# A waiting list cut in half, an edge load in two portions, and five small moves in a two-layer graph kernel

## The chip, the cores and the metric

The kernel runs on the 8 cores of one Trainium2 chip. Each core computes one of the 8 batch elements from its own copy of the program; nothing is exchanged between cores. The metric is device time in microseconds (us) of the slowest core, as the median of several runs.

## The reference

Each batch element has 1024 nodes with 256 features, `x`. `adj` is a 1024 x 1024 matrix of zeros and ones, the same for all cores.

```python
# first layer: attention over the edges, 8 heads of 32
q, k, v = (split_heads(x @ W.T + b) for each of Wq, Wk, Wv)
scores = q @ k.T / sqrt(32);  scores[adj == 0] = -inf
out = softmax(scores) @ v                     # heads joined to 256 features
x = layernorm(x + out @ Wo.T + bo)
# second layer: a sum over edges
mi, mj = x @ Wi.T, x @ Wj.T                   # W = [Wi, Wj]
out = deg[:, None] * (mi + b) + adj @ mj      # deg: edges of a node
x = layernorm(x + out)
```

## The kernel before

The first layer is cut into 64 **units**. A unit is one head and one tile of 128 queries against all 1024 keys. Eight units (4 heads x 2 query tiles) are an **octet**; two octets cover a **pair** of query tiles with all 8 heads. There are 8 octets and 4 pairs.

All engines walk the same list of **steps** u = 0 to 75 (`STEPS`), each with its own program in its own order. In step u:

- TensorE (PE) makes the scores of unit u (`score`, L1038), turns the probabilities of unit u - 3 so that keys lie on partitions (`turn`, two halves of up to four 128 x 128 transposes, L1025), and in every second step multiplies two key tiles of an octet with the values (`multiply`, L1014, result in the bank `pv`). At the end of a step `use_misc` does the work listed for that step: the projection by Wo (`project_out`, L906, steps `WO_STEPS` of a pair), the turning of the normed rows (`turn_x1`, L916), the products of the second layer (`second_layer`, L926), the turning of the softmax's reciprocals (`turn_recip`, L934).
- VectorE (DVE) adds the mask to the scores of unit u - 1 and writes them out of the score bank (L759, `lowered`), copies the second half of a turned unit into `probsT` (L784), and does the small work: scaling of an octet's result (`attnT`, L778, `ATTN_STEP`), adding the projection to the rows (`add_attention`, L702, `ADD_STEP`), statistics (L708, `STAT_STEPS`), the norm (`normalise`, L721, `NORM_STEPS`), the low part of the messages (L728) and the node's own product (`own`, L734, `OWN_STEPS`).
- ScalarE (ACT) takes exponentials (L624), copies the first half of a turned unit (L609) and, for the units in `ACT_BOTH`, the second half as well (L613).
- GpSimd (POOL) prepares the reciprocals (L447, L454, L459), the power for the norm (`deviation`, L465), and in steps 33 to 62 puts together the last two of eight key tiles, which for units 24 to 55 come by DMA instead of TensorE: SyncE (SP) issues a DMA transpose per unit (`cross`, L380) and four copies per four units (`bring_together`, L391), and POOL's `join` (L490, L493) writes them into `probsT`. A `multiply` of the last two key tiles waits for `joined`.

PE turns into three banks of PSUM. `placed` gives each use of a bank its place in a rotation by a rough count of turns (`HOLD`); at run time PE waits for the semaphore of the bank's last user.

Three places of the order matter here. First, the q and k of all heads are laid out in `q_stack` and `k_stack` by DMAs that SP and POOL share: of each head's four late query copies POOL issues two, the low parts (`POOL_LATE`), from `attnT`, and SP two, the high parts, from `w_sb` (L329). `attnT` is later overwritten by the scaled result of octet 0, so DVE waits before that:

```python
if o == 0:
    for h in range(HG):
        wait_stacked(dve, 1, h)   # SP's and POOL's copies of group 1
        wait_late(dve, 1, h)      # SP's and POOL's late query copies
nc.vector.tensor_tensor(attnT[...], pv[:, 0:2 * P], recipT[:, :], ALU.mult)
```

Second, the second layer needs the transposed `adj` as eight tiles of edges of 512 KB. They overwrite `q_stack[0]` (tiles 0 to 3) and `k_stack[0]` (tiles 4 to 7), and POOL issues them as DMAs in step 58 (L529), after the last landing that `join` needs. POOL's list for the steps behind it has the joins of units 52 and 53 (step 61), the reciprocals of octet 6 (step 62), the joins of units 54 and 55 (step 62), and from step 65 the work for the last two pairs.

Third, at the end, PE gathers the messages over the edges tile by tile (`gather_from`, L1047): tile 0 in step 67, tiles 1 and 2 behind the steps, tiles 3 to 7 last of all.

Of the kernel before, what the change touches and what calls it, by code (L numbers as in the profile page):

```python
# [21 lines left out]
NT = N // P  # L22
# [10 lines left out]
OCT = 2 * HG  # L33
PAIRS = NT // 2
UNITS = H * NT
# [6 lines left out]
XBAR_FROM, XBAR_END = 24, 56  # L42
PE_TILES, LONG_RING = NT - 2, 5
BEHIND = 4
EDGE_STEP, JOIN_STEPS, VALUES_STEP, EDGES_STEP = 9, (9, 10), 18, 58
BANKS = 3
# [3 lines left out]

ACT_BOTH = (0, 1, 3, 16, 25, 28, 31, 32, 36, 40, 41, 42, 44, 47, 48, 55, 56, 57, 59, 60, 62, 63)

# [15 lines left out]
POOL_STACKS = (1, 3, 5, 7)  # L68
POOL_LATE = (1, 3)
# [5 lines left out]

WO_STEPS, ADD_STEP, STAT_STEPS, AGGR_STEP, EPS_STEP, NORM_STEPS, X1T_STEP = (29, 29), 29, (30, 31), 32, 34, (36, 36), 37
MLP_STEPS, HIGH_STEPS, LOW_STEPS, OWN_STEPS = ((39, 39), (41, 42)), (40, 42), (40, 42), (41, 42)

# [28 lines left out]

HOLD = {"head1": 1, "turn": 1, "piece": 1, "v": 3, "q": 3, "recip": 2, "wo": 5, "x1T": 2, "mlp": 5}

# [30 lines left out]
def gnn_layers(nc, x, xT, adj, adjT, ident_in, wqk, bqk, wvT, bv, woT, bo, wijT, bias, out):  # L140

    with ExitStack() as ctx:
# [196 lines left out]
        def wait_late(eng, g, h):  # L339
            eng.wait_ge(sp_late[g][h], (STACKS - len(POOL_LATE)) * 16)  # L340
            eng.wait_ge(pool_late[g][h], len(POOL_LATE) * 16)
# [69 lines left out]
        def _(pool):  # L411
# [96 lines left out]
            for u in range(VALUES_STEP, STEPS):  # L508
# [11 lines left out]
                if 0 <= u - VALUES_STEP < 4 * G:  # L520
                    order_values(u - VALUES_STEP)
                if u == EDGES_STEP:

                    pool.wait_ge(scored, UNITS - OCT)

                    n = (XBAR_END - XBAR_FROM) // 4 - 1
                    pool.wait_ge(paired_in[n % 2], 64 * (n // 2 + 1))
                    for t in range(NT):
                        pool.dma_start(edges[t], adjT[t * P:(t + 1) * P, :]).then_inc(edges_in[t], 16)  # L529
# [130 lines left out]
        def _(dve):  # L660
# [88 lines left out]
            for u in range(STEPS):  # L749
# [19 lines left out]
                if at == 0 and 0 <= o < OCTETS:  # L769
                    dve.wait_ge(pv_made, OCT * (o + 1))  # L770
                    dve.wait_ge(recipT_kept, o + 1)
                    if o // 2 >= 2:
                        dve.wait_ge(wo_made, o // 2 - 1)
                    if o == 0:
                        for h in range(HG):
                            wait_stacked(dve, 1, h)
                            wait_late(dve, 1, h)
                    nc.vector.tensor_tensor(attnT[:, o // 2 % 2, o % 2, :], pv[:, 0:2 * P], recipT[:, :], ALU.mult).then_inc(attn_made, 1)  # L778
                t = u - LAG
# [378 lines left out]
```

## Time and profile before

| | |
|---|---|
| median of 3 runs | 205.58 us (205.52 to 205.82) |
| the profiled execution | 205.87 us |
| span of its slowest core (core 0) | 203.8 us |
| spans of the eight cores | 199.4 to 203.8 us |
| PE busy, share of the span | 190.5 us, 93% |
| DVE, ACT, POOL busy | 140.0, 145.3, 84.0 us |

The span is the time from a core's first to its last instruction; what the metric holds beyond it (2.07 us in the profiled execution) lies outside of the trace. All times in rows are from the start of a core's span. An engine's idle time ahead of an instruction stands in brackets with what ended it.

### The profile page before, as it was taken

How to read it: one execution, taken by the hardware profiler on the slowest of the kernel's cores; microseconds unless marked ns; L12 is line 12 of the kernel's file. 1: busy time of each engine (PE TensorE's matmuls, PEld its weight loads, DVE VectorE, ACT ScalarE, POOL GpSimd, SP SyncE). 2: the span in 40 equal slices, each digit the busy share in tenths (PEclk: the TensorE clock that was granted, in tenths of full speed). 3: DMA queues.
4: the chain of work that ended last, by engine and by line, in shares of the span. 5: the costliest groups of instructions: out<-in, count | busy, mean ns of one | idle time of the engine just before them, and what ended most of it. 6: DMA issues, size and time to landing. Idle time of an engine off the chain costs nothing.

```text
span 203.8 us, 4256 instructions; the slowest of 8 cores (199.4 to 203.8 us)
## 1 busy us (share of the span) xinstructions
PE 190.5 (93%) x1532; PEld 143.3 (70%) x1532; DVE 140.0 (69%) x291; ACT 145.3 (71%) x279; POOL 84.0 (41%) x139
## 2 busy tenths in 40 slices
PE   8799999999997999999997999999999969999990
PEld 8665997966774776766675776557777747699980
DVE  0046867798969798799894758999776741161584
ACT  2146787898994999979995699889779873201452
POOL 1327273929300089016436406654550992512000
PEclk9999999999999999999999999999999999999999
DMA  5789899988799403557669884657555499000023
GB/s 80 217 123 238 183 189 202 230 234 200 137 209 253 136 0 68 64 116 124 100 126 126 88 156 105 126 107 116 123 98 81 156 329 343 0 0 5 0 95 111
DMA packets 35108, 27.48 MB, mean 135 GB/s; under 512 B 20048, under 2 KB 29648, under 8 KB 34960
## 3 DMA queue, kind: packets, MB, share of 16 engines
q1 hardware_dynamic: 30192, 16.20, 38.1%
q0 software_dynamic: 4032, 10.10, 22.4%
q10 hardware_dynamic: 864, 0.92, 1.8%
q8 instruction: 12, 0.20, 0.5%
q14 instruction: 8, 0.07, 0.1%
HBM read 12.52 MB, written 1.05 MB: 67 GB/s over the span
## 4 chain that ended last, share of the span: by engine, by line
PE 33%; issue 31%; POOL 19%; DVE 7%; DMA 5%; ACT 1%; SPq 1%; POOLq 0%; DVEq 0%
PE bank L1025 6%; POOL probsT L493 5%; PE bank L879 4%; POOL probsT L490 4%; PE scores L1047 4%; PE bank L891 4%; PE bank L926 3%; PE pv L1014 3%; DMA wqk_sb<-wqk_dram 3%; PE scores L1038 3%; PE pv L879 3%; DMA k_parts<-xT_sb 2%; POOL wv_sb L500 2%; POOL deg_bias L473 2%; DVE stats L834 1%
## 5 line engine op out<-in xcount | busy, mean ns | idle before, releaser
L759 DVE CUSTOM_DVE_ANT_0 ring<-scores,mask 128x1024 f32<-128x1024 f32 x56 | 67.6, 1212 | 3.0 <-PE scores L1038 2.7
L624 ACT ACTIVATE ring<-ring,low 128x1024 f32<-128x1024 f32 x56 | 64.3, 1148 | 5.5 <-DVE low L759 5.4
L1025 PE MATMUL bank<-ident,ring 128*128 128x128 f32 x396 | 62.7, 277 | 1.9 <-DVE probsT L784 1.0
L1025 PEld LDWEIGHTS bank<-ident,ring 128*128 128x128 f32 x396 | 46.4, 140 | 20.9 <-issue 11.2
L1038 PE MATMUL scores<-k_stack,q_stack 128*128 128x512 f32 x128 | 59.3, 476 | 0.5 <-DVE low L759 0.5
L609 ACT ACTIVATE probsT<-bank 128x512 f32<-128x512 f32 (+1 forms) x64 | 34.5, 539 | 11.7 <-PE bank L1025 10.1
L784 DVE COPY probsT<-bank 128x512 f32<-128x512 f32 (+1 forms) x42 | 26.2, 624 | 9.7 <-PE bank L1025 9.4
L1014 PE MATMUL pv<-probsT,v_rows 128*32 128x256 f32 x448 | 29.8, 385 | 0.1
L1038 PEld LDWEIGHTS scores<-k_stack,q_stack 128*128 128x128 f32 x128 | 23.7, 190 | 2.0 <-DVE low L759 1.5
L1014 PEld LDWEIGHTS pv<-probsT,v_rows 128*32 128x32 f32 x448 | 12.0, 109 | 12.0 <-issue 6.6
L493 POOL COPY probsT<-k_parts 128x512 uint16<-128x512 uint16 x16 | 11.4, 773 | 12.5 <-DMA k_parts<-xT_sb 12.5
L490 POOL COPY probsT<-k_parts 128x1024 uint16<-128x1024 uint16 x8 | 10.7, 1361 | 14.1 <-DMA k_parts<-xT_sb 14.1
L926 PE MATMUL bank<-w_sb,x1T 128*128 128x256 f32 x64 | 15.5, 382 | 0.0
L926 PEld LDWEIGHTS bank<-w_sb,x1T 128*128 128x128 f32 x64 | 11.8, 190 | 2.0 <-issue 0.4
L613 ACT ACTIVATE probsT<-bank 128x384 f32<-128x384 f32 (+1 forms) x22 | 11.9, 539 | 1.4 <-PE bank L1025 1.0
L454 POOL TENSOR_TENSOR guard<-sums,recip 128x8 f32<-128x8 f32 x8 | 1.7, 208 | 26.7 <-DVE recip L793 26.7
L578 ACT ACTIVATE parts<-bank 128x256 fp32r<-128x256 f32 x8 | 3.1, 383 | 11.8 <-PE bank L926 11.8
L879 PE MATMUL bank<-xT_sb,wqk_sb 128*128 128x256 f32 (+1 forms) x32 | 10.0, 445 | 1.2 <-DMA wqk_sb<-wqk_dram 1.2
L778 DVE TENSOR_TENSOR attnT<-pv,recipT 128x256 f32<-128x256 f32 x8 | 3.4, 422 | 10.9 <-PE pv L1014 9.0
L624 ACT ACTIVATION_READ_ACCUMULATOR ring<-ring,low 128x1 f32 x56 | 10.8, 193 | 0.0
L728 DVE TENSOR_TENSOR parts<-bank,parts 128x256 fp32r<-128x256 f32 x8 | 3.4, 422 | 10.3 <-ACT parts L578 10.3
L759 DVE CUSTOM_DVE_ANT_0 wqk_sb<-scores,mask 128x1024 f32<-128x1024 f32 x8 | 9.7, 1207 | 0.1
(107 smaller groups left out, 276.2 us busy)
## 6 DMA issues: line engine op xcount, KB each, us to landing
k_parts<-xT_sb SPq DMA_DIRECT2D x32, 128.0 KB, 3.2
q_stack<-adjT_dram POOLq DMA_DIRECT2D x4, 512.0 KB, 7.0
k_stack<-adjT_dram POOLq DMA_DIRECT2D x4, 512.0 KB, 10.5
mask<-adj_dram POOLq DMA_DIRECT2D x6, 256.0 KB, 8.4
k_stack<-k_parts SPq DMA_DIRECT2D x8, 128.0 KB, 3.9
k_stack<-k_parts POOLq DMA_DIRECT2D x8, 128.0 KB, 3.5
rows<-x_dram SPq DMA_DIRECT2D x1, 1024.0 KB, 11.7
xT_sb<-xT_dram SPq DMA_DIRECT2D x3, 256.0 KB, 6.9
```

The lines of the kernel that those rows point to most:

```text
L490: pool.tensor_copy(to.rearrange("p u k (n b) -> p b u (k n)", b=2), halves.rearrange("p b u k n -> p b u (k n)")).then_inc(joined, 1)
L493: copy = pool.tensor_copy(to.rearrange("p k u (n b) -> p b u k n", b=2)[:, b], halves[:, b])
L609: nc.scalar.activation(turned_place(t, 0), turned_tiles(bank, t), ACT.Copy).then_inc(turned_kept[bank], 1)
L613: nc.scalar.activation(turned_place(t, 1), turned_tiles(bank, t), ACT.Copy).then_inc(turned_kept[bank], 1)
L624: act.activation(ring_of(e), ring_of(e), ACT.Exp, bias=low[:, e:e + 1], scale=-1.0, accum_out=sums[:, e // OCT % 2, e % OCT:e % OCT + 1]). ...
L759: nc.vector.tensor_tensor_reduce(ring_of(e), scores[:, e % 2, :], mask[:, query_tile(e), :], -SCALE, 3e38, ALU.add, ALU.min, low[:, e:e + ...
L784: nc.vector.tensor_copy(turned_place(t, 1), turned_tiles(bank, t)).then_inc(turned_kept[bank], 1)
L879: mm = nc.tensor.matmul(bank[:, 0:end - first].rearrange("p (i n) -> p i n", n=QUARTER), wqk_sb[:, g, "kq".index(kind), c, :], xT_sb[:, qu ...
L926: mm = nc.tensor.matmul(mlp_banks[t][:, cols], x1T[:, t // 2 % 2, c, t % 2 * P:(t % 2 + 1) * P], w_sb[:, c, cols], start=(c == 0), stop=(c ...
L1014: mm = nc.tensor.matmul(pv[h * DH:(h + 1) * DH, 0:2 * P], values(o, k)[:, h * DH:(h + 1) * DH], turned_of(o, h, k), start=(k == 0), stop=( ...
L1025: mm = nc.tensor.transpose(banks[bank][:, c * P:(c + 1) * P], ring_of(t)[:, k * P:(k + 1) * P], ident[:, :])
L1038: mm = nc.tensor.matmul(scores[:, u % 2, j * HALF:(j + 1) * HALF], q_stack[g][:, h, q * P:(q + 1) * P], k_stack[g][:, h, j * HALF:(j + 1) ...
```

## The change

- Ahead of the scaling of octet 0, DVE waits for POOL's copies of group 1 alone, and no longer for SP's.
- POOL issues edge tiles 0 to 3 in step 58 and tiles 4 to 7 in step 62, behind that step's join.
- The projection's first half moves from step 29 of a pair to step 28; the addition on DVE from 29 to 30; the statistics from 30 and 31 to both in 31; the norm of the pair's first tile from 36 to 35; own products from 41 and 42 to 40 and 43.
- ACT copies the second halves of 20 units instead of 22: units 31, 41, 47 and 63 go to DVE, units 20 and 52 come to ACT.
- The planner counts one turn more for the bank of the last late query projection (`HOLD`, q).

```diff
-EDGE_STEP, JOIN_STEPS, VALUES_STEP, EDGES_STEP = 9, (9, 10), 18, 58
+EDGE_STEP, JOIN_STEPS, VALUES_STEP, EDGES_STEPS = 9, (9, 10), 18, (58, 62)
...
-ACT_BOTH = (0, 1, 3, 16, 25, 28, 31, 32, 36, 40, 41, 42, 44, 47, 48, 55, 56, 57, 59, 60, 62, 63)
+ACT_BOTH = (0, 1, 3, 16, 20, 25, 28, 32, 36, 40, 42, 44, 48, 52, 55, 56, 57, 59, 60, 62)
...
-WO_STEPS, ADD_STEP, STAT_STEPS, AGGR_STEP, EPS_STEP, NORM_STEPS, X1T_STEP = (29, 29), 29, (30, 31), 32, 34, (36, 36), 37
-MLP_STEPS, HIGH_STEPS, LOW_STEPS, OWN_STEPS = ((39, 39), (41, 42)), (40, 42), (40, 42), (41, 42)
+WO_STEPS, ADD_STEP, STAT_STEPS, AGGR_STEP, EPS_STEP, NORM_STEPS, X1T_STEP = (28, 29), 30, (31, 31), 32, 34, (35, 36), 37
+MLP_STEPS, HIGH_STEPS, LOW_STEPS, OWN_STEPS = ((39, 39), (41, 42)), (40, 42), (40, 42), (40, 43)
...
-HOLD = {"head1": 1, "turn": 1, "piece": 1, "v": 3, "q": 3, "recip": 2, "wo": 5, "x1T": 2, "mlp": 5}
+HOLD = {"head1": 1, "turn": 1, "piece": 1, "v": 3, "q": 4, "recip": 2, "wo": 5, "x1T": 2, "mlp": 5}
...
-                if u == EDGES_STEP:
-
-                    pool.wait_ge(scored, UNITS - OCT)
-
-                    n = (XBAR_END - XBAR_FROM) // 4 - 1
-                    pool.wait_ge(paired_in[n % 2], 64 * (n // 2 + 1))
-                    for t in range(NT):
+                if u in EDGES_STEPS:
+                    if u == EDGES_STEPS[0]:
+
+                        pool.wait_ge(scored, UNITS - OCT)
+
+                        n = (XBAR_END - XBAR_FROM) // 4 - 1
+                        pool.wait_ge(paired_in[n % 2], 64 * (n // 2 + 1))
+                    for t in range(4) if u == EDGES_STEPS[0] else range(4, NT):
                         pool.dma_start(edges[t], adjT[t * P:(t + 1) * P, :]).then_inc(edges_in[t], 16)
...
                         for h in range(HG):
-                            wait_stacked(dve, 1, h)
-                            wait_late(dve, 1, h)
+                            dve.wait_ge(pool_stacked[1][h], len(POOL_STACKS) * 16)
+                            dve.wait_ge(pool_late[1][h], len(POOL_LATE) * 16)
```

## Rows read from the trace of the kernel before

**Rows 1.** Span of one core, with its mean granted clock of TensorE.

```profile
core 7: 203.8 us, clock 0.985
```

**Rows 2.** Waits of PE, core 0: total us, times, longest.

```profile
PE pv L1014 <- POOL probsT L493: 1.3, 1, 1.3
...
PE bank L1025 <- DVE probsT L784: 1.0, 1, 1.0
...
PE bank L934 <- POOL recip_cols L459: 0.8, 1, 0.8
PE pv L1014 <- POOL probsT L490: 0.8, 1, 0.8
PE scores L1038 <- DVE low L759: 0.5, 1, 0.5
```

**Rows 3.** Stretches of core 0: length, busy time by engine, clock, DMA.

```profile
111.00:133.00 22.00, 21.25 (x169) 14.81 (x165) 17.38 (x34) 18.04 (x37) 9.57 (x12) 1.00 0.70 119
133.00:158.00 25.00, 24.98 (x216) 17.96 (x215) 19.80 (x40) 21.50 (x43) 9.77 (x14) 1.00 0.59 106
158.00:166.50 8.50, 6.91 (x63) 4.81 (x65) 5.74 (x13) 7.41 (x14) 8.41 (x14) 1.00 0.72 220
166.50:198.50 32.00, 31.92 (x270) 27.57 (x258) 13.77 (x45) 9.75 (x20) 7.99 (x10) 1.00 0.24 87
```

**Rows 4.** Timeline about DVE's wait, core 0: start, length, instruction, idle.

```profile
45.92 3.42 POOL L329 DMA_DIRECT2D q_stack<-attnT  x7
...
58.58 0.36 ACT L599 ACTIVATE recipT<-bank 128x256 f32<-128x256 f32 x1
...
61.05 0.42 DVE L778 TENSOR_TENSOR attnT<-pv,recipT 128x256 f32<-128x256 f32 x1 [1.92 <-DMA q_stack<-w_sb]
```

**Rows 5.** Line L329, the late query copies of both queues.

```profile
DMA to landing us min/median/max: 2.1/3.9/8.9
```

**Rows 6.** Stretches of cores 0, 1, 7 in that order, columns as in rows 3.

```profile
58.00:64.00 6.00, 4.52 (x34) 3.10 (x27) 4.08 (x8) 3.88 (x8) 0.00 (x0) 1.00 1.02 233
...
58.00:64.00 6.00, 5.97 (x53) 4.54 (x51) 5.64 (x11) 5.04 (x12) 0.00 (x0) 1.00 0.92 215
...
162.00:172.00 10.00, 8.79 (x83) 6.26 (x84) 1.85 (x8) 4.01 (x8) 5.11 (x8) 0.83 0.84 245
```

**Rows 7.** Timeline of POOL and PE about the edge loads, core 0.

```profile
158.01 2.26 POOL L529 DMA_DIRECT2D q_stack<-adjT_dram  x4 [5.68 <-DMA k_parts<-xT_sb]
...
160.26 2.12 POOL L529 DMA_DIRECT2D k_stack<-adjT_dram  x4
...
164.51 1.34 POOL L490 COPY probsT<-k_parts 128x1024 uint16<-128x1024 uint16 x1
...
165.91 1.07 PE L1014 MATMUL pv<-probsT,wv_sb 128*32 128x256 f32 x16 [0.78 <-POOL probsT L490]
...
189.14 2.08 PE L1047 MATMUL scores<-parts,k_stack 128*128 128x256 f32 x16
```

**Rows 8.** Line L529, the edge loads.

```profile
DMA to landing us min/median/max: 5.9/9.0/11.6
```

**Rows 9.** Groups of instructions: busy, mean ns, idle before them.

```profile
L702 DVE TENSOR_TENSOR rows<-bank,rows 128x512 f32<-128x512 f32 x4 | 2.8, 691 | 5.6 <-PE bank L906 5.6
...
L784 DVE COPY probsT<-bank 128x512 f32<-128x512 f32 (+1 forms) x42 | 26.2, 624 | 9.7 <-PE bank L1025 9.4
```

**Rows 10.** Timeline, core 0: the addition of the second pair.

```profile
122.97 0.69 DVE L702 TENSOR_TENSOR rows<-bank,rows 128x512 f32<-128x512 f32 x1 [2.76 <-PE bank L906]
```

**Rows 11.** Timeline, core 0: joins, power and scores about the first norm.

```profile
95.47 2.82 POOL L493 COPY probsT<-k_parts 128x512 uint16<-128x512 uint16 x4 [1.10 <-DMA k_parts<-xT_sb]
...
97.26 1.22 DVE L759 CUSTOM_DVE_ANT_0 ring<-scores,mask 128x1024 f32<-128x1024 f32 x1
...
98.22 0.73 POOL L465 TENSOR_TENSOR rstd<-var_eps,neg_half 128x2 f32<-128x2 f32 x1
```

**Rows 12.** Line L695 on DVE, the masks: ns min, median, max.

```profile
L695 DVE TENSOR_SCALAR mask<-mask x6: 417/418/1246, 51.9 to 126.8; 128x1024 bf16<-128x1024 bf16 x6
```

## The prediction, made before the change was run

> **What bounds the kernel now.** I read the spans of the cores first, then PE's share of the span, then PE's own waits, then the stretches, and only then the timeline about each wait. PE is busy for 190.5 of 203.8 us on core 0. The reader is to see in the stretches that this is no average over good and bad parts: in the 25 us to 158 and in the 32 us to 198.5 PE has no free time at all (24.98 and 31.92 us busy), while in the 22 us to 133 it lacks 0.75 and in the 8.5 us to 166.5 it lacks 1.59 [rows 3]. PE works through its list in order and nothing shortens its work here, so what the change is worth is the PE waits that it takes away less those that it makes. The list of PE's waits has few large ones [rows 2]: 1.3 us for a join in the middle, 1.0 and 0.5 us for DVE, 0.8 and 0.8 us for POOL. The 1.0 and 0.5 lie about 62 us, behind DVE's wait; the two of 0.8 lie about 165 us, behind the edge loads. DVE, ACT and POOL matter only where PE waits for them.
>
> The cores differ. Core 1 has no wait at 62 us: PE is busy for 5.97 us there, on core 0 for 4.52 [rows 6]. Core 7 is as slow as core 0 with a mean clock of 0.985 [rows 1], and the drop is in one place, the 10 us to 172, granted at 0.83 [rows 6]. So the slowest core must be asked twice.
>
> **Part 1, DVE's wait.** DVE idled 1.92 us for SP's copies before it scaled octet 0, at 61.05, so it was ready at 59.13 [rows 4]. What is late next? POOL issued the last of its copies by 45.92 + 3.42 = 49.34, and with the longest landing of that line, 8.9 us, they are in at 58.24 [rows 4, 5]; ACT's copy of the reciprocals ends at 58.58 + 0.36 = 58.94 [rows 4]. Both are ahead of 59.13, so no other wait takes the place, and the write is into `attnT`, which SP's copies don't read. Behind the waiting instruction DVE holds the copy and the score of the next unit, and PE waits for both, with the 1.0 and 0.5 us of rows 2. The gain is bounded by PE's busy time on cores 1 and 0, 5.97 - 4.52 = 1.45, and by DVE's 1.92. I take the middle: **-1.7**.
>
> **Part 2, edges.** POOL waited until 158.01 for the last landing, then issued eight loads in 2.26 + 2.12 us, and only then, from 162.38, joined units 52 and 53, made the reciprocals, and joined 54 and 55 from 164.51 to 165.85; PE's product started at 165.91 behind it [rows 7]. With four loads ahead instead of eight, everything behind 160.26 is 2.12 us earlier: the second join ends at 163.73. PE would have come to its product at 165.91 - 0.78 - 0.81 = 164.3 (its two waits of rows 2 and 7 taken off), so both waits go, with 0.6 us in hand. The gain lies between PE's free time of the stretch, 1.59 [rows 3], and the 2.12 of the loads. I take **-1.8**. The cost: tiles 4 to 7 are issued from 163.73 to 165.85 and land, with the longest 11.6 us [rows 8], by 177.5; PE reads the first of `k_stack` in the last gathers, such as that at 189.14 [rows 7]. The 11 us between hide it: 0. POOL's list behind the second portion starts at 165.85 as it does now, while PE is 1.8 us earlier; the stretch behind it has no PE wait on POOL [rows 3], so I take 0, and 1.8 if that cover is too short (a rival below).
>
> **Part 3, projection, addition, statistics.** The same 32 matmuls and four additions are issued; only their step changes. Now DVE stands before its addition until both halves of the projection are through, 5.6 us in four times, 2.76 at the second pair [rows 9, 10]; queued behind it are the next score and copy, hence ACT's exponential and PE's turn. With the first half a step earlier and the addition a step later DVE has a score to do meanwhile. PE can get back no more than it lacks in the stretch, 0.75 us to 133 [rows 3], and no less than 0: I take **-0.5**. At the first pair the next PE wait is the 1.3 us for a join [rows 2], which is fed by DMA, so what PE gains before it, it waits there: 0. At the third pair PE has nothing free to 158 [rows 3]: 0. On the other side, the projection's bank is read a step later and given away a step earlier; if an addition of 0.69 us [rows 10] fell fully into PE's way at each of three pairs, that would cost 2.1. DVE now makes it right behind a copy that it doesn't wait for, so I take 0.
>
> **Part 4, norm a step earlier.** This one adds a wait. In step 35 the norm needs POOL's power, and POOL has two steps' joins ahead of it: they end at 95.47 + 2.82 = 98.29, the power at 98.22 + 0.73 = 98.95. DVE would be free for it at 97.26, where the next score starts now [rows 11]. So DVE stands 1.69 us at the first pair, with the next score behind it, and ACT and PE behind that. PE has two score banks and the 1.3 us wait for the next join to lose it in. Bounds: 0, and 1.69 at each of the two pairs with joins. I take **+0.2**.
>
> **Part 5, the rest.** Own products: the same eight, one a step earlier, one later; 0, hidden by DVE's free time (140.0 of 203.8 us busy). Copies: two more on DVE of 0.62 us each [rows 9], 1.25 us in 64 units, hidden by the same, two fewer on ACT; 0, and 1.25 at most if each fell on PE's wait. The bank of the late query projection: one turn moves to another bank; 0.
>
> **Two rules.** One of six masks took 1246 ns where the middle one took 417 [rows 12]. The Trainium skill, GPSIMD Engine Reference, Key points, says that POOL shares its way into SBUF with DVE and that certain DVE instructions contend with it. By that rule the earlier norm could be drawn out beside a join. In rows, 0.83 us for each of two pairs would make 1.7 us more. But the norm waits for a power that POOL issues behind those joins, so it can't run beside them; it gets a small chance. The other: core 7's clock fell to a mean of 0.83 of the 2.4 GHz level in a stretch in which PE was free for 1.2 of 10 us, while core 0, with 1.6 of 8.5 us free, kept 1.00 [rows 3, 6]. The Trainium skill, TensorE: Matmul & The Clock Gate, Part 1, says that an idle TensorE runs at half clock until it is busy again. By the rule the drop goes with the waits; by core 0 it is a matter of chance, and may return on some core.
>
> **The sum.** Core 0: -1.7 - 1.8 - 0.5 + 0.2 = -3.8, from the profiled 205.87 to 202.1. Core 7, without the wait at 62 us: -1.8, the drop's 10 x (1 - 0.83) = 1.7, and -0.3 of parts 3 and 4: -3.8 as well. The median of the runs is 0.29 below the profiled execution, so I predict 205.58 - 3.8 = **201.8 us**. With the far bounds, -1.92 - 2.12 - 0.75 = -4.8, it is 200.8.
>
> **Rivals.**
> - *The chain of joins gives it back.* PE's largest wait is for a join, which itself waited 1.10 us for DMA [rows 2, 11]. If those landings don't move with PE, the first 1.7 and the 0.5 are waited out there, and only part 2 stays: 205.58 - 1.8 = 203.8. Against it: a transpose is issued when its probabilities are there, and these come earlier too. 0.17.
> - *POOL's last list is too late.* The second portion stands before the powers and reciprocals of the last pairs, and PE waits for these: 201.8 + 1.8 = 203.6. 0.08.
> - *The clock stays low on a core* as on core 7 now: 201.8 + 1.7 = 203.5. 0.07.
> - *The norm is drawn out beside joins*: 201.8 + 1.7 = 203.5. 0.03.
> - *Slower, through part 4.* If DVE's 1.69 us passes to PE in full at all three pairs, it costs 5.1 against 4.0 of gains: 205.58 - 4.0 + 5.1 = 206.7. It decides from 1.3 us a pair. For it: the power is behind joins that wait for DMA. Against it: the third pair has no join ahead, and the first has 1.3 us of cover. 0.06.
> - *No change*: another core's landings decide, and it has none of these waits. 205.6. Against it: cores 0 and 7 are both slowest and both have part 2. 0.05.
> - The forecast, 200.3 to 202.9: 0.54.
>
> **How the numbers follow.** About 0.2% can be told from no change. All cases but the last two rivals are faster: 0.54 + 0.17 + 0.08 + 0.07 + 0.03 = 0.89; same 0.05; slower 0.06. The range reaches up to the rival at 203.8 and down by the far bounds and half a microsecond more, for waits at the first pair that I took as 0: 200.3 to 203.9.
>
> **What would show it.** Part 1: DVE's scaling of octet 0 starts right behind ACT's copy of the reciprocals, and no core has a PE wait on DVE about 62 us. Part 2: the join of units 54 and 55 ends before PE asks for it, no wait on POOL there, the k_stack loads land before PE's last gathers. Part 3: DVE's idle time before the addition falls from 5.6 us to under 1. Part 4: DVE idles 1 to 2 us for the power at the first pair, and PE's clock is full on every core to the end. I am wrong if PE's wait for joins grows by the microseconds that part 1 frees, or if a new PE wait on POOL stands behind 166 us.

## The result, and the profile after

The changed kernel ran in 204.55 us (median of 20 runs, 203.68 to 210.54), the kernel before beside it in 206.24. The ratio of comparable runs is 0.9924, with a 95% interval of 0.9899 to 0.995. That is 1.6 us faster, where 3.8 were forecast: the direction was right, the size less than half. The profiled execution took 204.58 us with a span of 202.8. In some runs of this and of the experiments a die ran all through at a granted clock of about 0.86; these are left out everywhere, and spans and stretches below are of cores with a mean clock of at least 0.98.

The spans of three cores of the changed kernel, as in [rows 1]:

```profile
core 0: 200.9 us, clock 0.991
...
core 6: 202.8 us, clock 0.990
core 7: 202.0 us, clock 0.989
```

Core 0 fell by 2.9 us and core 7 by 1.8, but core 6 is now the slowest. Before, the cores lay between 199.4 and 203.8; now they lie between 200.7 and 202.8. The slow ones became faster and the fast ones slower. But each of these is one execution, and no core is slow by itself. In some 50 timed runs of the kernel before, taken with the experiments, every core had spans from under 200 to over 205 us, and the means of the eight lie between 201.9 and 203.2. In the 20 runs of the changed kernel the means lie between 201.0 and 201.7. So what one core gained or lost from one trace to the other is in part the chance of that execution, and the stretches below tell more than the spans.

To see where, I cut each core's time at the moments when DVE has masked and summed the scores of a unit. In the timeline that is the row below, here that of unit 24 and of unit 34 on core 0 of the changed kernel. Between them lie 20.88 us.

```profile
73.73 0.08 DVE L760 DVE_READ_ACCUMULATOR2_ANT low<- 128x1 f32 x1
...
94.61 0.08 DVE L760 DVE_READ_ACCUMULATOR2_ANT low<- 128x1 f32 x1
```

| core 0, us | before | after | difference |
|---|---|---|---|
| start to unit 16 | 59.05 | 58.29 | -0.76 |
| unit 16 to 24 (part 1 lies here) | 17.60 | 15.44 | -2.16 |
| unit 24 to 60 (parts 3 and 4, the joins) | 79.27 | 79.83 | +0.56 |
| unit 60 to 63 | 8.07 | 8.06 | 0 |
| unit 63 to PE's last weight load (part 2 lies here) | 34.02 | 32.54 | -1.48 |
| from there to the end | 5.80 | 6.71 | +0.91 |
| span | 203.82 | 200.88 | -2.94 |

PE's waits in the changed kernel, cores 0, 1 and 6 in that order (total us, times, longest), as in [rows 2]:

```profile
PE pv L1016 <- POOL probsT L493: 0.8, 1, 0.8
...
PE pv L1016 <- POOL probsT L493: 1.7, 1, 1.7
...
PE scores L1040 <- DVE low L760: 1.5, 1, 1.5
```

All four waits that the prediction wanted gone from core 0 are gone: 1.0 and 0.5 at DVE, 0.8 and 0.8 at POOL. What is left in the middle of the kernel is, but for 0.5 and 0.3 us on cores 2 and 3 about 135 us, one wait between 98 and 109 us, and it has two forms. Cores 0, 1, 3, 4 and 5 wait for a join (0.4 to 1.7 us), cores 2, 6 and 7 for scores that DVE holds back (1.4 to 2.1 us). Before, all eight waited for a join, 1.2 to 1.4 us on cores 0, 4 and 7 and 0.2 to 0.8 on the others (core 0's is in [rows 2]).

Stretches of core 0 after, as in [rows 3, 6]: length, busy time by engine, clock, DMA.

```profile
58.00:64.00 6.00, 5.97 (x54) 4.51 (x52) 5.43 (x11) 5.03 (x10) 0.00 (x0) 1.00 0.94 260
95.00:111.00 16.00, 14.85 (x119) 10.14 (x117) 12.40 (x25) 12.92 (x28) 6.56 (x11) 1.00 0.83 120
```

PE is busy for 5.97 of the 6 us about the old wait, as core 1 was before. In the 16 us from 95 it lacks 1.15.

DVE's scaling of octet 0 on core 0 after, as in [rows 4]; it now stands behind nothing but ACT's copy and its own last score:

```profile
57.82 0.36 ACT L600 ACTIVATE recipT<-bank 128x256 f32<-128x256 f32 x1
...
58.29 0.42 DVE L780 TENSOR_TENSOR attnT<-pv,recipT 128x256 f32<-128x256 f32 x1
```

POOL and PE about the edge loads, core 0 after, as in [rows 7]:

```profile
155.15 2.25 POOL L530 DMA_DIRECT2D q_stack<-adjT_dram  x4 [4.95 <-DMA k_parts<-xT_sb]
...
159.56 1.37 POOL L490 COPY probsT<-k_parts 128x1024 uint16<-128x1024 uint16 x1
...
160.81 2.19 POOL L530 DMA_DIRECT2D k_stack<-adjT_dram  x4
...
161.46 1.07 PE L1016 MATMUL pv<-probsT,wv_sb 128*32 128x256 f32 x16
```

The join is through at 160.93, PE asks at 161.46 and waits for nothing: 0.5 us in hand, where 0.6 was said.

Now the first norm, as in [rows 11]. First core 0, then core 6 of the changed kernel:

```profile
92.82 2.81 POOL L493 COPY probsT<-k_parts 128x512 uint16<-128x512 uint16 x4 [1.54 <-DMA k_parts<-xT_sb]
95.57 0.73 POOL L465 TENSOR_TENSOR rstd<-var_eps,neg_half 128x2 f32<-128x2 f32 x1
...
96.33 0.41 DVE L722 TENSOR_SCALAR rows<-rows,moments,rstd 128x256 f32<-128x256 f32 x1 [1.65 <-POOL rstd L465]
...
95.70 2.81 POOL L493 COPY probsT<-k_parts 128x512 uint16<-128x512 uint16 x4 [2.95 <-PE pv L1016]
98.46 0.73 POOL L465 TENSOR_TENSOR rstd<-var_eps,neg_half 128x2 f32<-128x2 f32 x1
...
99.22 0.41 DVE L722 TENSOR_SCALAR rows<-rows,moments,rstd 128x256 f32<-128x256 f32 x1 [3.25 <-POOL rstd L465]
...
100.83 0.50 PE L1040 MATMUL scores<-k_stack,q_stack 128*128 128x512 f32 x1 [1.53 <-DVE low L760]
```

On core 0 DVE stands 1.65 us, almost to the digit what the prediction worked out (1.69). On core 6 it stands 3.25 us, since the joins ahead of the power start later. Counted from the end of unit 24's exponentials they start after 16.8 to 17.0 us on five cores and after 18.3 to 18.5 on cores 2, 6 and 7. In the kernel before it was 16.9 to 17.2 on all eight.

### The profile page after: what moved, and what is told of

Read it like the earlier page. It is cut to its first block and busy times, and to the rows that moved or that the text cites. A ratio compares the mean times of both kernels' runs of the same rounds, so it can differ in the third digit from the quotient of the medians.

```text
span 202.8 us, 4252 instructions; the slowest of 8 cores (200.7 to 202.8 us)
## 1 busy us (share of the span) xinstructions
PE 190.1 (94%) x1532; PEld 142.7 (70%) x1532; DVE 139.7 (69%) x293; ACT 145.1 (72%) x277; POOL 84.2 (42%) x139
## 5 line engine op out<-in xcount | busy, mean ns | idle before, releaser
L1027 PEld LDWEIGHTS bank<-ident,ring 128*128 128x128 f32 x396 | 46.7, 140 | 18.9 <-issue 9.0
L610 ACT ACTIVATE probsT<-bank 128x512 f32<-128x512 f32 (+1 forms) x64 | 34.5, 539 | 9.0 <-PE bank L1027 7.2
L786 DVE COPY probsT<-bank 128x512 f32<-128x512 f32 (+1 forms) x44 | 27.2, 619 | 10.5 <-PE bank L1027 10.3
L928 PE MATMUL bank<-w_sb,x1T 128*128 128x256 f32 x64 | 15.5, 382 | 0.0
L614 ACT ACTIVATE probsT<-bank 128x512 f32<-128x512 f32 (+1 forms) x20 | 10.9, 543 | 1.7 <-PE bank L1027 1.0
L625 ACT ACTIVATE wqk_sb<-wqk_sb,low 128x1024 f32<-128x1024 f32 x8 | 9.2, 1149 | 0.3 <-DVE low L760 0.3
```

The lines of the kernel that those rows point to most:

```text
L610: nc.scalar.activation(turned_place(t, 0), turned_tiles(bank, t), ACT.Copy).then_inc(turned_kept[bank], 1)
L614: nc.scalar.activation(turned_place(t, 1), turned_tiles(bank, t), ACT.Copy).then_inc(turned_kept[bank], 1)
L625: act.activation(ring_of(e), ring_of(e), ACT.Exp, bias=low[:, e:e + 1], scale=-1.0, accum_out=sums[:, e // OCT % 2, e % OCT:e % OCT + 1]). ...
L786: nc.vector.tensor_copy(turned_place(t, 1), turned_tiles(bank, t)).then_inc(turned_kept[bank], 1)
L928: mm = nc.tensor.matmul(mlp_banks[t][:, cols], x1T[:, t // 2 % 2, c, t % 2 * P:(t % 2 + 1) * P], w_sb[:, c, cols], start=(c == 0), stop=(c ...
L1027: mm = nc.tensor.transpose(banks[bank][:, c * P:(c + 1) * P], ring_of(t)[:, k * P:(k + 1) * P], ident[:, :])
```

## The experiments

Eighteen kernels. Their stretches are the medians over the cores of each trace that count, cut at the same moments as above. The last column is the mean span over all such cores in the timed runs, less that of the kernel before in the same call; it is good to some 0.5 us.

| kernel | cores | 16-24 | 24-34 | 34-44 | 44-60 | 24-60 | 63-last weights | mean span against before |
|---|---|---|---|---|---|---|---|---|
| before | 8 | 16.80 | 20.48 | 22.33 | 35.80 | 78.63 | 33.60 | 0 |
| changed | 8 | 15.46 | 20.71 | 23.75 | 35.64 | 80.02 | 32.54 | see below |
| parts 1 and 2 | 6 | 15.82 | 20.47 | 22.51 | 35.80 | 78.75 | 32.54 | -1.8 |
| part 1 | 8 | 15.82 | 20.56 | 22.20 | 35.80 | 78.58 | 33.48 | -1.2 |
| part 2 | 6 | 16.97 | 20.51 | 21.99 | 35.79 | 78.23 | 32.54 | -1.5 |
| 1, 2 and 4 (norm) | 7 | 15.82 | 20.51 | 22.26 | 35.81 | 78.67 | 32.54 | -1.3 |
| 1, 2 and 3 (projection) | 8 | 15.83 | 19.86 | 23.70 | 35.48 | 79.51 | 32.54 | -1.1 |
| 1, 2 and 5 (rest) | 6 | 15.46 | 21.51 | 21.97 | 35.57 | 79.13 | 32.54 | -1.7 |
| changed, without 4 | 3 | 15.46 | 20.83 | 23.24 | 35.73 | 79.40 | 32.54 | -1.6 |
| changed, without 3 | 4 | 15.46 | 21.52 | 21.80 | 35.57 | 78.89 | 32.53 | -1.2 |
| changed, power ahead | 2 | 15.46 | 20.84 | 22.90 | 35.28 | 79.01 | 32.53 | -1.1 |
| 1, 2, copies on POOL | 5 | 15.82 | 20.42 | 28.27 | 35.85 | 84.87 | 32.53 | +3.4 |
| changed, power ahead, copies on POOL | 8 | 15.46 | 20.87 | 23.64 | 36.09 | 81.27 | 32.54 | +0.1 |
| 1, 2, 3, addition late | 8 | 15.82 | 19.87 | 22.58 | 35.78 | 78.37 | 32.54 | -2.1 |
| changed, addition late | 8 | 15.46 | 20.70 | 23.95 | 35.43 | 80.04 | 32.54 | -0.9 |
| changed, power ahead, addition late | 4 | 15.46 | 20.80 | 22.92 | 35.11 | 78.68 | 32.54 | -1.6 |
| changed without 3, addition late | 2 | 15.46 | 21.46 | 21.86 | 36.35 | 79.66 | 32.53 | -1.7 |
| 1 to 4, power ahead, addition late | 8 | 15.82 | 19.87 | 23.33 | 36.23 | 79.17 | 32.54 | -1.0 |
| changed, again | 8 | 15.46 | 20.69 | 24.82 | 36.60 | 82.24 | 32.53 | +0.1 |

**The norm back in step 36, all else as changed.**

```diff
-NORM_STEPS ... (35, 36)
+NORM_STEPS ... (36, 36)
```

> The changed kernel with the norm of a pair's first tile put back into step 36, all else as changed. Theory N (the norm in step 35 makes DVE stand for POOL's power behind the joins, 1.65 us on core 1 of the changed kernel, and that reaches PE, directly or through the exponentials, SP's transposes and the join): about 1.6 us faster than the changed kernel's 204.55, 202.9, a ratio to the kernel before of 0.984, PE's waits for scores at 98 us and for the join at 107 us down to 0.5 or less on every core. Theory J (SP's transposes and their landings bound the first octet with joins, whatever DVE does): no change from 204.5, PE's join wait at 107 us stays at 1 to 1.8 on some cores. Theory O (the moved projection and addition, the copies or the own products cost it): no change from 204.5 and the loss is spread over other waits.

Measured: a mean span of 201.1 us against 201.3 of the changed kernel, no 1.6 us. DVE's stand is gone, but on core 0 of this kernel PE waits 1.9 us for the join instead:

```profile
PE pv L1016 <- POOL probsT L493: 1.9, 1, 1.9
```

So theory N in its plain form fell: the norm's place alone isn't what was lost. Only three cores of this trace count, so its row in the table is rough.

**Parts 1 and 2 alone, and each of them.** The kernel before with the two edits of the code that are no step moves.

> The kernel before with the shorter waiting list and the edges in two portions only; every step, ACT's copies and the bank's place as before. Theory N: the sum of the two, 1.7 + 1.8 less what a mean over cores takes off, so 202.5 to 203.4, at or up to 0.5 above the kernel with only the norm put back. Theory J: 204.5, as the changed kernel, since the joins take the first of them back. Theory O: clearly faster than the kernel with only the norm put back, by 0.5 us or more.

> The kernel before with the shorter waiting list alone. Prediction's price: 1.7 us faster, 203.9 against 205.6. Theory N has nothing against it but that cores 1, 3 and 5 had no such wait, so that only cores 0, 4 and 6 gain and the slowest core falls by 0.5 to 1.7. Theory J: within 0.3 us of the kernel before, with PE's join wait of 1.3 us at 107 us on core 0 grown to 2.5 or more.

> The kernel before with the edge loads in two portions alone. All theories: 1.3 to 1.8 us faster, 203.8 to 204.3 against 205.6, PE's two waits of 0.8 us for POOL at 165 us gone on every core. If it gives less than 1.0, the second portion delays POOL's last list, and a PE wait on POOL or on the edge tiles stands behind 166 us.

Measured: with part 1, units 16 to 24 take 15.80 to 15.82 us on every core, where before they took 15.82 to 17.65. Core 0 gained 1.8, core 1 nothing. With part 2, PE reaches its last weights 32.53 to 32.55 us behind unit 63 on every core, before 32.54 to 35.68. As means over the eight cores that is 0.95 us for part 1 and 1.15 for part 2 (33.61 to 32.46), where 1.7 and 1.8 were forecast. Neither is taken back at the first octet with joins: units 24 to 60 stay at 78.2 to 78.8. PE's waits of core 0 with part 1 alone show it; the join wait went from 1.3 [rows 2] down to 0.5, not up to 2.5:

```profile
PE pv L1014 <- POOL probsT L490: 0.8, 1, 0.8
PE bank L934 <- POOL recip_cols L459: 0.7, 1, 0.7
PE pv L1014 <- POOL probsT L493: 0.5, 1, 0.5
```

The two alone give 1.8 us of mean span, as much as the ratio of the whole change. So the other three parts together gave nothing or took. With one comparable run each, 203.45 for the pair against 207.7, the times don't say more.

**Parts 3, 4 and 5, each added to parts 1 and 2.**

```diff
+NORM_STEPS (35, 36)                                        # part 4
...
+WO_STEPS (28, 29), ADD_STEP 30, STAT_STEPS (31, 31)        # part 3
...
+ACT_BOTH, OWN_STEPS and HOLD["q"] as in the changed kernel # part 5
```

> Parts 1 and 2 with part 4 alone added (the norm of a pair's first tile in step 35). Yardstick, the time DVE takes from masking unit 24 to masking unit 60: 78.7 us as a mean of the eight cores of the kernel before, 80.2 of the changed kernel. Theory N (the norm's stand behind the joins passes to PE): 1.0 to 1.7 us more than with parts 1 and 2 alone on nearly every core, in the stretches that hold units 34 to 37 and 50 to 53, so about 80.0 and a mean span 1 us above the 200.9 of parts 1 and 2. Theory O (parts 3 and 5 cost it): under 0.4 more, 78.7 to 79.1. Prediction on record: 0.2 more.

> Parts 1 and 2 with part 3 alone added (projection's first half in step 28, addition in 30, both statistics in 31; the norm in 36). Units 24 to 60: the prediction on record says 0.5 us less than parts 1 and 2 alone, so 78.2; theory O says 0.4 to 1.0 more, 79.1 to 79.7, mostly between units 34 and 44, since both statistics stand in one step ahead of a score; theory N says no more than 0.2 either way.

> Parts 1 and 2 with part 5 alone added (ACT's copies of 20 units instead of 22, own products in 40 and 43, one turn more for the bank of the last query projection). Prediction on record: 0. From the changed kernel's trace: units 16 to 24 take 15.45 us instead of the 15.8 of parts 1 and 2 if the bank or the copy of unit 20 does it, 0.35 us gained; units 24 to 60: theory O 0.3 to 0.6 us more than 78.7 (two more copies on DVE between units 31 and 47), theory N none.

Measured: part 4 alone costs nothing (78.67 against 78.75), though DVE's longest stand for the power is 1.6 to 2.4 us: theory N missed by a microsecond. Part 5 gains 0.36 ahead of unit 24 and loses 0.38 behind it: 0 in sum. Part 3 costs 0.8 us, 79.51 against 78.75, where -0.5 was forecast. As means over the eight cores, against the kernel before: it gains 0.5 to unit 34 and 0.2 behind unit 44 and loses 1.5 between 34 and 44, in sum 0.9. A part of this is the clock. On cores 1 and 3 PE's wait for the join is 2.0 us long, and the granted clock of the next 3 us is 0.50, which is the lower of its two levels (1.2 of 2.4 GHz). Core 1 of this kernel:

```profile
PE pv L1016 <- POOL probsT L493: 2.2, 2, 2.0
...
110.00:113.00 3.00, 3.00 (x10) 2.27 (x9) 1.97 (x3) 1.58 (x3) 0.97 (x1) 0.50 1.47 121
```

PE does 10 instructions in these 3 us and is busy all the time. Core 4 of parts 1 and 2 alone has the same behind a wait of 2.0 us. Without these three cores the cost between units 24 and 60 is 0.6 us (79.24 against 78.64): it stays, but smaller. PE's waits of core 2, a core without such a fall, first with parts 1 and 2, then with part 3 added:

```profile
PE pv L1016 <- POOL probsT L493: 0.6, 1, 0.6
```

```profile
PE pv L1016 <- POOL probsT L493: 1.8, 1, 1.8
```

So PE doesn't only wait for the join by what it had gained: the join comes later, too. The way from unit 24's exponentials to the end of the last join of that octet is 31.4 us with parts 1 and 2 and 31.8 with part 3 (31.2 before, 31.8 in the changed kernel). ACT is 0.56 us faster over units 24 to 34, SP is not (it issues its transposes and copies at the same times behind unit 24's exponentials as without part 3), so at unit 33 SP issues its transpose 2.7 us behind ACT instead of 2.2. And the first joins start late on half of the cores: 18.0 to 18.4 us behind unit 24's exponentials on four of eight cores, on the others 17.0 to 17.2. In all traces with SP's own copies: without part 3 none of 47 cores is above 17.3; with it 21 of 57 are below 17.3 and 36 at 17.9 to 18.9, with none between. On the late cores there is a stretch in which hardly anything moves. Core 6, first with part 3, then without (the last two numbers are the DMA share and GB/s):

```profile
91.50:93.00 1.50, 1.33 (x10) 0.97 (x9) 1.50 (x3) 1.50 (x4) 0.33 (x1) 1.00 1.60 161
93.00:94.50 1.50, 1.48 (x13) 0.76 (x16) 1.50 (x4) 1.50 (x4) 0.00 (x0) 1.00 0.05 6
```

```profile
91.50:93.00 1.50, 1.50 (x11) 1.17 (x10) 1.50 (x5) 1.50 (x3) 0.78 (x1) 1.00 1.05 141
93.00:94.50 1.50, 1.49 (x9) 0.81 (x7) 1.50 (x4) 1.50 (x5) 1.14 (x2) 1.00 0.52 99
```

One thing in the traces goes with it. While the kernel runs, each core's DMA queues also bring in 12 blocks of 16 KB of instructions. On core 6 with part 3 such a block (the queue named "instruction") begins in the first of the two stretches above; without part 3 it comes later, between 94 and 96 us. DMA by queue, 91.5 to 93 us, core 6, with part 3 and then without:

```profile
q1 hardware_dynamic: 719, 0.22, 153.6%
q8 instruction: 1, 0.02, 6.6%
...
xT_sb<-ring SPq DMA_TRANSPOSE x2, 4.1
```

```profile
q1 hardware_dynamic: 710, 0.21, 104.6%
...
xT_sb<-ring SPq DMA_TRANSPOSE x2, 2.8
```

On all 36 late cores such a block starts 15.5 to 16.5 us behind unit 24's exponentials, on the 68 others not before 17.5. No run moved the block by itself, so that it is what holds SP's copies is not shown; it is a coincidence on every one of 104 cores.

**Part 3 alone undone.**

> The changed kernel with part 3 alone undone (projection's halves in step 29, addition in 29, statistics in 30 and 31). If the parts add up as they did one by one (part 3 0.76 over, part 4 0.1 under, part 5 0.4 over between units 24 and 60, 0.35 under before): units 24 to 60 in 79.0, 1.0 under the changed kernel's 80.0, mean span 200.5 against 201.3. If part 3's moves are only dear together with the norm's: 78.6 or less. If part 3 is not what costs: 79.8 or more.

Measured: 78.89, where 79.0 was worked out from the parts. The list of PE's waits of cores 0 and 1 holds no join at all. Part 3 is what costs in the changed kernel, by 1.1 us between units 24 and 60. That is a reading of the stretch: the mean span, 1.2 under the kernel before, can't be told from the changed kernel's.

**The power ahead of the joins.**

```diff
-(EPS_STEP + 1, deviation)
+(EPS_STEP, deviation)
```

> The changed kernel, norm in step 35 as changed, but POOL's power moved one step earlier, ahead of the joins of step 34 (units 26 and 27 of the first pair). Theory N: DVE's stand of 1.65 us for the power falls to 0.5 or less and PE's wait for scores at 98 us (1.5 us on cores 2, 6, 7) goes, the join behind the power comes 0.7 us later at most: units 24 to 60 in 79.0 to 79.4 instead of 80.2, a mean span 0.8 to 1.2 us under the changed kernel's 201.3. If the norm's place costs something else than the wait for the power (0.41 us more of DVE's time in a full step, say), no change from 80.2.

Measured on two traced cores only: 78.6 and 79.5, mean span 201.05. DVE's stand falls to 0.3 us on core 0, but only to 1.8 on core 1, where the first join is late. Core 0's rows show a price that the changed kernel didn't have:

```profile
94.49 0.73 POOL L465 TENSOR_TENSOR rstd<-var_eps,neg_half 128x2 f32<-128x2 f32 x1
95.18 1.55 POOL L493 COPY probsT<-k_parts 128x512 uint16<-128x512 uint16 x2
95.25 0.85 DVE L722 TENSOR_SCALAR rows<-rows,moments,rstd 128x256 f32<-128x256 f32 x1 [0.29 <-POOL rstd L465]
```

Now the norm runs beside a join and takes 0.85 us instead of 0.41. The Trainium skill, GPSIMD Engine Reference, Key points, says that POOL and DVE share their way into SBUF and that some DVE instructions contend there; the trace agrees, with 0.44 us for this one. It took 0.84 to 0.86 us on every core that counts in the four kernels with the power ahead.

**Eight copies from SP to POOL.** To shorten SP's list in units 24 to 33, its eight copies of the first octet were issued by POOL in steps 31 and 35, on semaphores of their own.

> Parts 1 and 2, and the eight copies behind the first eight DMA transposes (units 24 to 31) issued by POOL in steps 31 and 35 instead of by SP between its transposes. Theory J, as the traces now put it: in every kernel so far the way from unit 24's exponentials to the end of the first octet's last join took 30.5 to 32.5 us, and SP issued without a break in it, 1.8 to 3.8 us behind ACT by unit 33. With eight copies of 0.6 us less in SP's queue SP's delay behind ACT at unit 33 falls under 1 us and that way to 28.5 to 30; units 24 to 44 fall from 43.0 to 41.5 to 42.3 if nothing else in that stretch binds. Theory L (the landings and gaps between them set the pace, not the queue's issuing): the way stays at 30.5 or more.

> Parts 1, 2 and 3 and the eight copies on POOL. Theory J: what part 3 gains before unit 34 (0.6 us, 19.9 instead of 20.5) is no longer waited out behind it: units 24 to 60 come to 0.3 to 0.8 us under the same kernel with part 3 undone, instead of 0.76 over it. Theory P (part 3 costs DVE or ACT time in its own step and the joins only show it): it stays 0.5 or more over it.

> All five parts, the power one step earlier, and the eight copies on POOL: a try at a version that beats both. Theory J: units 24 to 60 in 77 to 78 us against 80.0 of the changed kernel, mean span 199.3 to 200.0 on cores with a full clock. If POOL's eight issues of 0.55 us make the power or the first joins late, DVE waits at the norm for 1 us or more and it comes out at 79 to 80.

Measured: 34 to 44 takes 28.3 us, 5.8 more. POOL's own list stood ahead, core 2 of the first of these:

```profile
94.77 2.82 POOL L495 COPY probsT<-k_parts 128x512 uint16<-128x512 uint16 x4 [2.34 <-DMA k_parts<-xT_sb]
97.52 0.92 POOL L467 TENSOR_TENSOR rstd<-var_eps,neg_half 128x2 f32<-128x2 f32 x1
98.41 2.56 POOL L505 DMA_DIRECT2D k_parts<-xT_sb  x4
106.04 1.43 POOL L495 COPY probsT<-k_parts 128x512 uint16<-128x512 uint16 x2 [5.07 <-DMA k_parts<-xT_sb]
```

The copies are issued behind the joins and the power and land 5 us after the last issue, so the join starts 30.3 us behind unit 24's exponentials on this core, with parts 1 and 2 26.2. PE pays for these 4 us in full and more: it waits 2.1 us for the join and another 0.8 to 1.7 for the reciprocals that POOL makes behind it, and on all five cores the clock falls behind these waits, to a mean of 0.88 to 0.94 between units 34 and 44. Later groups lose nothing (44 to 60 in 35.85). As a test between J and L it is void; it shows that the joins have no slack. With part 3 added, no core of the trace counts; its mean span was 0.1 under the kernel before, and why it lost so much less isn't shown. The Trainium skill, DMA: Bandwidth & Descriptors, SWDGE vs HWDGE vs iDMA, says that POOL's and SP's transfers run on the same 16 DMA engines, each of which takes turns between their queues. By that, moving a copy to POOL's queue gives it no engine of its own; here the copies landed in 4.0 us on POOL's queue and 3.2 on SP's (medians).

**POOL's addition behind the join.** In step 38 POOL adds the second layer's bias to the rows (1.28 us) ahead of the join of units 30 and 31, on which PE waits. Moved behind it, the same join is 1.28 us earlier, and nothing changes on DVE or ACT.

```diff
-for s, work in (..., (EPS_STEP + 1, deviation), (X1T_STEP + 1, bias_x1)):
+for s, work in (..., (EPS_STEP + 1, deviation)):
...
 join(u - s + 2 * j)
+p, at = divmod(u - X1T_STEP - 1, 2 * OCT)
+if at == 0 and 0 <= p < PAIRS - 1:
+    bias_x1(p)
```

> Parts 1, 2 and 3, and POOL's addition of the second layer's bias to the rows (1.28 us) moved from in front of the join of units 30 and 31, and of that of units 46 and 47, to behind it. Theory J (the join sets PE's time, and part 3's gain is waited out there): PE's wait for the join falls from 1.8 to 2.4 us to 0.5 to 1.1, units 34 to 44 take 22.4 to 22.8 us instead of 23.7, units 24 to 60 take 78.2 to 78.6 instead of 79.5. Theory P (part 3 costs DVE and ACT time): within 0.3 of 79.5.

> The changed kernel with POOL's addition behind the join. Theory J: units 24 to 60 in 78.9 to 79.3 instead of 80.0, PE's join wait of 0.3 to 1.8 us gone or under 0.5; what is left over parts 1 and 2 alone is DVE's stand for the power. Theory P: 79.8 or more.

> All five parts, the power a step earlier, and the addition behind the join: a try at a version that beats both. With neither DVE's stand nor the join wait: units 24 to 60 in 77.8 to 78.3, units 16 to 24 in 15.45, mean span of cores with a full clock 199.9 to 200.4 against 201.3 of the changed kernel. If the next wait of the joins (SP's queue) takes over: 78.5 to 79.0.

> The changed kernel without part 3, with the addition behind the join. Without part 3 PE had no wait for the join in that kernel, so theory J says no change: units 24 to 60 in 78.7 to 79.0 (78.9 without the move). A gain of 0.5 or more would say that the addition's place matters by itself, not through PE's join wait.

Measured with parts 1 to 3: 34 to 44 in 22.58 instead of 23.70, 24 to 60 in 78.37 instead of 79.51, as theory J said and theory P did not. POOL's rows with the addition ahead (core 2, parts 1 to 3) and behind (core 5 of the run here):

```profile
102.75 1.44 POOL L493 COPY probsT<-k_parts 128x512 uint16<-128x512 uint16 x2 [6.15 <-DMA k_parts<-xT_sb]
...
104.97 1.28 POOL L479 TENSOR_TENSOR rows<-rows,deg_bias 128x512 f32<-128x512 f32 x1
106.19 1.42 POOL L493 COPY probsT<-k_parts 128x512 uint16<-128x512 uint16 x2
```

```profile
103.06 1.44 POOL L493 COPY probsT<-k_parts 128x512 uint16<-128x512 uint16 x2 [4.89 <-DMA k_parts<-xT_sb]
...
105.28 1.44 POOL L493 COPY probsT<-k_parts 128x512 uint16<-128x512 uint16 x2
106.65 1.29 POOL L479 TENSOR_TENSOR rows<-rows,deg_bias 128x512 f32<-128x512 f32 x1
```

On the changed kernel the same move gave nothing, 80.04, and the expected 78.9 to 79.3 missed. No core waits for a join any more; every core waits for scores behind a norm, 0.2 to 1.6 us (six at the first pair, cores 0 and 5 only at the second), core 4 for instance:

```profile
PE scores L1043 <- DVE low L763: 1.6, 1, 1.6
```

So in the changed kernel two waits stood side by side, each nearly as long as the other: take one away and the other is there. With the norm back the join held PE (first experiment); with the join early the norm did. With both taken away, by the power a step earlier, 24 to 60 came to 78.68. That is 1.3 us under the changed kernel and just short of the 77.8 to 78.3 expected. Without part 3 there was no join wait to shorten; two cores, 78.9 and 80.4, leave that open.

The kernel with parts 1, 2 and 3 and the late addition has the lowest ratio of all: 0.9834 of the time before, interval 0.9721 to 0.9947, from five and two runs. It can't be told apart from the changed kernel with both waits taken away (0.9842) or, by the mean span, from parts 1 and 2 alone. Against the changed kernel with the same move in the same call its mean span is 1.2 us shorter (200.2 and 201.4, each to 0.4).

**Parts 1 to 4 with both waits taken away, and the changed kernel again.** Both on another chip.

> Parts 1 to 4, without part 5, with the power a step earlier and POOL's addition behind the join, so that neither the join nor the norm's stand should be waited for. If these two waits are all that parts 3 and 4 cost: units 24 to 34 in 19.9, 34 to 44 in 22.0 to 22.6, 24 to 60 in 77.3 to 78.2, mean span 200.0 or less. If part 4's early norm costs more than its wait: 78.6 or more, above the 78.4 of the kernel with the norm in 36.

> The changed kernel, nothing altered. All theories: units 16 to 24 in 15.5, 24 to 60 in 80.0, mean span 201.3 on cores with a full clock; per core either PE's wait for scores about 98 us or its wait for the join about 107 us, their sum 1.3 to 2.2.

Measured: the changed kernel came to 0.9965 of the time before, interval 0.9926 to 1.0004, no gain that can be told. Units 24 to 60 took 82.2 us instead of 80.0; on four of the eight cores the clock fell as well, and the other four took 80.6 to 82.2. DVE and POOL on core 5, and PE's wait there:

```profile
95.42 2.81 POOL L493 COPY probsT<-k_parts 128x512 uint16<-128x512 uint16 x4 [3.32 <-DMA k_parts<-xT_sb]
98.18 0.73 POOL L465 TENSOR_TENSOR rstd<-var_eps,neg_half 128x2 f32<-128x2 f32 x1
98.94 0.41 DVE L722 TENSOR_SCALAR rows<-rows,moments,rstd 128x256 f32<-128x256 f32 x1 [3.62 <-POOL rstd L465]
```

```profile
PE scores L1040 <- DVE low L760: 3.2, 2, 1.9
```

Here the joins started late (18.2 to 18.9 us) on all eight cores, and PE waits 1.6 to 3.5 us for scores on each. The price of the early norm is thus no constant: it is what the joins ahead of the power are late by. Parts 1 to 4 with both waits taken away came to 0.9905 (0.9869 to 0.9941) beside it, 0.6% under the changed kernel, but with 79.17 between units 24 and 60 over the 77.3 to 78.2 expected. PE still waits 0.6 to 1.3 us for scores: the power is ahead of the second join but behind the first, and the first is late on five of eight cores. With the norm in 36, as in parts 1 to 3 with the late addition, DVE stands 0.6 us or so for the power on most cores, and PE has no wait of 0.3 us or more for scores.

## Why the prediction was wrong, step by step

**What bounds the kernel**: right between unit 16 and PE's last weights. Nearly all that is gained or lost there stands in the list of PE's waits, and the rest is the clock that fell behind some of them. The start (0.76 us on core 0) and the end don't go by PE's waits.

**Part 1, -1.7**: right, with its mechanism. Alone it took 1.8 us off core 0. But four of the eight cores had less than 0.6 us of it to lose, and the mean over eight is 0.95.

**Part 2, -1.8**: right in kind, a little large: 1.5 on core 0, and 3.1 on core 7 with the clock's dip, where 1.8 + 1.7 was said. The mean over eight is 1.15. The powers and reciprocals of the last pairs weren't late, and the granted clock was 1.00 on all cores from 158 to 172 us.

**Part 3, -0.5**: the step that failed. The idle time ahead of the addition did fall from 5.6 to 0.5 us, and the second pair did give the half microsecond (units 44 to 52 in 17.98 instead of 18.47), of which 0.3 is left at unit 60. What failed is the sentence on the first pair, "what PE gains before it, it waits there: 0". PE gains 0.5 to unit 34 and loses 1.5 by unit 44 (1.1 without the cores whose clock fell). The exponentials of unit 29 come 1.2 us earlier, but SP's chain of transposes and copies goes no faster for it, and the join comes later besides. Units 24 to 60 measured +0.8 us in place of -0.5 (+0.6 without those cores), and with POOL's addition out of the join's way, +0.8 became -0.4. That the joins give something back was among the rivals, for the first 1.7 and the 0.5. Part 1's gain wasn't given back: the chain starts at unit 24, so what is gained ahead of unit 24 moves it along.

**Part 4, +0.2 with 1.69 as its bound**: the sum was about right by itself (-0.1 with parts 1 and 2), the bound wasn't. The 1.69 was read from a row in which the joins ahead of the power were on time. They were 1.4 us late on three cores, DVE stood 3.1 to 3.3 us, and PE waited 1.4 to 2.1 us for scores on these. It takes part 3 for that: only kernels with part 3 had late first joins. Each edit was costed alone, and the two meet at one place.

**Part 5, 0**: right in sum; it is a gain of 0.36 ahead of unit 24 and a loss of 0.38 behind it.

**The two rules**: the norm ran in 0.41 us in the changed kernel on cores 0 and 6, as it waited for the joins to end. The Trainium skill's rule on the shared way into SBUF (GPSIMD Engine Reference, Key points) did show where the power was ahead. In the changed kernel no core's clock fell about 165 us. In the experiments it did fall behind single waits of PE of 1.6 to 2.1 us about 100 us, on some cores and not on others with as long a wait.

**The sum for the slowest core**: the second failure. It was made for cores 0 and 7 of one execution, which had more of these waits and dips than most; core 0 came to -2.9 and core 7 to -1.8. But the metric is the slowest of eight, and these waits are not those of every core. Forecast were 3.5 us for parts 1 and 2; over eight cores their stretches gave 2.1, and the two alone took 1.8 off the mean span. In the changed kernel the 1.4 us that units 24 to 60 lost were more than half of that. In its trace core 6 set the end, with a start 0.7 us later than before and a late first join.

**The end**: all eight cores took 6.2 to 7.3 us from PE's last weights to the end, 5.7 to 6.5 before. On cores 1 (before) and 7 (after) the work of all engines takes the same time there; what differs is the landing of the last rows. Nothing in the prediction covered that, and why isn't shown. Other kernels have both values, and so has the changed kernel itself, which took 5.7 to 6.8 us there on the other chip: it goes by the execution, not by the change.

What stays open: what holds the DMA engines nearly still for 1.5 us on the late cores. It goes with an early block of instructions on all of them, but no run shows that the block is the cause, nor why part 3 brings it early on about half of the cores, and on all eight in the run on the other chip.

## What to carry to other kernels

A wait that is taken away gives its time only as far as the next chain on which the same engine waits starts behind it: ask where that chain starts, and whether it runs at its own pace. An edit that moves work ahead of a chain with its own pace gains nothing, and an edit that is free alone can cost something where it meets another on the same wait: cost them together. And where the metric is the slowest of several cores, price a wait over all cores, and over more than one execution: the waits of the core that is slowest in one trace need not be those of the slowest core in the next run.

## What the runs showed of the hardware

- SP's way for the first octet, 10 transposes of 1.3 us and 8 copies of 0.6 with their landings, took 30.4 us at least from unit 24's exponentials to the last join's end, in every kernel with the old order on POOL; POOL's 1.28 us in front of that join was a part of it.
- The DMA engines stood nearly still for 1.5 us (6 GB/s on core 6 with part 3), and the three transposes that SP issued about then took 5.19 us instead of 3.93 without part 3. On every core whose first joins were late (36), and on none of the 68 others, a 16 KB block of instructions began to load 15.5 to 16.5 us behind unit 24's exponentials.
- Behind a single wait of PE of 2.0 us the granted clock was 0.50 for 3 us (core 1 with part 3). Core 0 of the same kernel waited nearly as long and kept 1.00.
- The norm on DVE took 0.85 us beside a POOL copy and 0.41 alone; two copies of the join took 1.55 us there and 1.47 without.
